# One scatter of full rows per expert block, and a closing sum that takes two slots of full rows at a time with its stores held back

**Trace summary.** How to read it: one execution, slowest core, us unless ns; L and a number is a source line. 1 busy time by engine, 2 the same in 40 slices (tenths; PEclk the granted TensorE clock), 3 DMA queues, 4 the chain that set the end, 5 groups by cost and what they waited for, 6 DMA issues and landing times.

```text
span 2444.4 us, 39783 instructions; the slowest of 8 cores (2409.4 to 2444.4 us)
## 1 busy us (share of the span) xinstructions
PE 2094.5 (86%) x12717; PEld 1204.2 (49%) x12905; DVE 940.9 (38%) x2004; ACT 977.7 (40%) x1949; POOL 548.0 (22%) x645
## 2 busy tenths in 40 slices
PE   3679799988898899888997899898998998888790
PEld 3445446644564457444654466445644574444340
DVE  7614342333324332434243423342243424342187
ACT  6614444353434443444344444444353434442000
POOL 0112222222222222222222122222222222222100
PEclk9889999999999999999999999999999999998895
DMA  8899999999999999999999999999999999999999
GB/s 281 196 187 176 181 172 179 172 178 175 181 180 182 180 170 178 176 183 181 168 178 179 180 182 174 183 179 178 180 184 176 179 179 182 182 181 235 250 294 309
DMA packets 107928, 466.64 MB, mean 191 GB/s; under 512 B 49744, under 2 KB 52432, under 8 KB 78160
## 3 DMA queue, kind: packets, MB, share of 16 engines
q0 software_dynamic: 92304, 386.20, 89.6%
q1 hardware_dynamic: 10256, 63.97, 8.1%
q10 hardware_dynamic: 5168, 13.92, 1.5%
HBM read 1371.56 MB, written 82.31 MB: 595 GB/s over the span
## 4 chain that ended last, share of the span: by engine, by line
PE 60%; DMA 24%; DVE 5%; issue 4%; ACT 3%; DVEq 2%; ACTq 1%; POOL 0%; SPq 0%; POOLq 0%
PE PM L620 21%; DMA ring<-wall 18%; PE PA L540 12%; PE PM L642 11%; PE PM L508 8%; DMA y4b<-y_scr 3%; DMA wend<-watt 2%; PE PM L599 1%; PE PA L560 1%; DVE resid L1176 1%; PE PA L575 1%; PE PA L558 1%; DMA ring<-wall,widx 1%; ACT sl L756 1%; PE PA L516 1%
## 5 line engine op out<-in xcount | busy, mean ns | idle before, releaser
L620 PE MATMUL PM<-ring,xT 128*128 128x384 bf16 x4096 | 729.2, 333 | 61.2 <-DMA ring<-wall 50.3
L620 PEld LDWEIGHTS PM<-ring,xT 128*128 128x128 bf16 x4096 | 403.6, 100 | 345.3 <-issue 93.4
L642 PE MATMUL PM<-ring,hT 128*128 128x512 bf16 x1465 | 384.7, 414 | 56.0 <-DVE hT L1265 22.0
L1289 POOL DMA_INDIRECT ring<-wall,widx x192 | 196.2, 1022 | 750.9 <-PE PM L620 365.2
L540 PE MATMUL PA<-xnT,wring 128*128 128x512 bf16 x1495 | 342.7, 379 | 2.2 <-issue 0.2
L754 ACT ACTIVATE sl<-gs 128x192 f32<-128x192 f32 x256 | 92.9, 363 | 592.7 <-DVE gs L1142 568.2
L642 PEld LDWEIGHTS PM<-ring,hT 128*128 128x128 bf16 x1536 | 156.6, 104 | 251.9 <-issue 117.7
L1149 DVE TENSOR_TENSOR gs<-gs,sl 128x192 f32<-128x192 f32 x256 | 91.6, 358 | 419.4 <-ACT sl L758 380.2
L1142 DVE TENSOR_SCALAR gs<-PM 128x192 f32<-128x192 f32 x256 | 91.2, 356 | 414.5 <-PE PM L620 402.4
L1283 POOL DMA_DIRECT2D ring<-wall x190 | 107.1, 564 | 631.3 <-PE PM L642 293.8
L540 PEld LDWEIGHTS PA<-xnT,wring 128*128 128x128 bf16 x1536 | 150.2, 98 | 178.4 <-issue 0.6
(11 more groups left out here) (148 smaller groups left out, 1986.8 us busy)
## 6 DMA issues: line engine op xcount, KB each, us to landing
ring<-wall POOLq DMA_DIRECT2D x190, 1536.0 KB
y4b<-y_scr SPq DMA_DIRECT2D x15, 2048.0 KB, 19.3
wring<-watt POOLq DMA_DIRECT2D x56, 512.0 KB
xstage<-x_tiles SPq DMA_DIRECT2D x16, 1024.0 KB, 19.4
resid<-x_tiles SPq DMA_DIRECT2D x1, 8192.0 KB, 49.9
out<-resid ACTq DMA_DIRECT2D x15, 512.0 KB, 20.1
xn_scr<-xn_tmp ACTq DMA_DIRECT2D x8, 512.0 KB, 27.5
wend<-watt POOLq DMA_DIRECT2D x8, 512.0 KB, 38.0
```

What stands on the lines that cost most here:

```text
L620: mm = tensor.matmul(out=PM[bank][:, 0:384], lhsT=xT[b % 2][:, k * P:(k + 1) * P], rhs=buf[:, k * 384:(k + 1) * 384], start=(k == 0), stop ...
L642: mm = tensor.matmul(out=PM[bank][:], lhsT=hT[:, j * P:(j + 1) * P], rhs=buf[:, j * 1024 + c * 512: j * 1024 + (c + 1) * 512], start=(j == ...
L1289: gpsimd.indirect_dma_start(out=ring[n % NR][:], out_offset=None, in_=wall_d[:], in_offset=bass.IndirectOffsetOnAxis(ap=widx[:, i * 33 + e ...
```

**Starting point.**

| what | number |
|---|---|
| median time, 3 runs | 2446.39 us |
| time of the profiled execution | 2446.01 us |
| its span on the slowest core (core 0) | 2444.4 us |
| spans of the 8 cores | 2409.4 to 2444.4 us |
| busy PE / DVE / ACT / POOL | 86% / 38% / 40% / 22% |
| mean busy share of the 16 DMA engines | 99% in nearly all slices |
| GB/s moved, slices 10 to 35 of 40 | 168 to 185 |
| GB/s moved, last four slices (61 us each) | 235, 250, 294, 309 |
| GpSimd's queue (q0) | 92304 packets, 386.20 MB, 89.6% of the DMA engines' time |
| chain that ended last | PE 60%, DMA 24%; of lines, ring<-wall DMA 18%, y4b<-y_scr DMA 3% |

**Task.**

```python
x = L0_attn_x                                   # (4, 2048, 2048) f32
xn = _layernorm(x)
# attention: 16 heads of 128, causal, rope and rms norm on q and k
qkv = einsum('btc,oc->bto', xn, W_qkv); ...
attn = softmax(where(causal, (q @ k^T) * scale, -1e9)) @ v
a = einsum('btc,oc->bto', attn, W_o)
# experts: 32, top 4 of a softmax router, weights made to sum to 1
g, u = split(einsum('TD,EDF->TEF', xn, gate_up_proj), 2)     # F = 2 * 768
y = einsum('TEF,EFD->TED', u * silu(g), down_proj)
moe = (y * router_weights[..., None]).sum(axis=1)
return x + a + moe
```

**Modification.** The two half-row scratch tensors become one, with rows of 8192 bytes; the two `yb` tiles become one of 2048 columns at the same place, with one semaphore, so a block has one scatter, issued after its second DN step, and the first copy of the next block waits for it. At the end a step `s` takes token tile `s // 2` and two of its four slots, in full rows (still 2 MB a load, 16 KB contiguous in a partition), where it took a half of the columns of all four slots. The sums begin at W tile 9. Stores are 1 MB, one a token tile (the last one in two parts), and each waits until load `min(2 * tb + 10, 15)` has landed.

```diff
-    y4_d = [nc.dram_tensor(f"y4_scr{i}", [4 * TOWN, D // 2], F32) for i in range(2)]
+    y4_d = nc.dram_tensor("y4_scr", [4 * TOWN, D], F32)
...
-    yb = [at(f"yb{i}", [P, D // 2], F32, M0 + 8192 + i * 4096) for i in range(2)]
+    yb = at("yb", [P, D], F32, M0 + 8192)
...
         if b >= 1:
-            scalar.wait_ge(y_sc[i], 16 * b)
-        scalar.copy(out=yb[i][:, 0:512], in_=PM[bank][:]).then_inc(m_free[bank], 1)
+            scalar.wait_ge(y_sc, 16 * b)
+        scalar.copy(out=yb[:, i * 1024:i * 1024 + 512], in_=PM[bank][:]).then_inc(m_free[bank], 1)
...
-        for s in range(2 * NT):
-            half, tb = s // NT, s % NT
-            scalar.wait_ge(cmb_dve, s + 1)
-            a_read(scalar, "W", 2 * half, tb)
-            a_read(scalar, "W", 2 * half + 1, tb)
-            parts = ((0, 1024),) if s < 2 * NT - 1 else ((0, 512), (512, 512))
-            for c0, n in parts:
-                if c0:
-                    scalar.wait_ge(cmb_dve, s + 2)
-                c0 += half * 1024
+        for tb in range(NT):
+            for og in range(4):
+                a_read(scalar, "W", og, tb)
+            s = min(2 * tb + 10, 2 * NT - 1)
+            scalar.wait_ge(y4_in[s % 3], 16 * (s // 3 + 1))
+            for half in range(1 if tb < NT - 1 else 2):
+                c0, n = half * (D // 2), D if tb < NT - 1 else D // 2
+                scalar.wait_ge(cmb_dve, 2 * tb + 2 + half)
                 scalar.dma_start(out=out_d[tb][:, c0:c0 + n],
                                  in_=resid[:, tb * D + c0:tb * D + c0 + n]).then_inc(out_st, 16)
...
     def dve_sum(vector, s):
-        half, tb = s // NT, s % NT
+        tb, pair = s // 2, s % 2
         vector.wait_ge(y4_in[s % 3], 16 * (s // 3 + 1))
-        cols = slice(tb * D + half * 1024, tb * D + half * 1024 + 1024)
-        for j in range(4):
-            vector.drain()
-            add = vector.scalar_tensor_tensor(...)
-        add.then_inc(cmb_dve, 1)
+        for c0, n in ((0, D),) if s < 2 * NT - 1 else ((0, D // 2), (D // 2, D // 2)):
+            cols = slice(tb * D + c0, tb * D + c0 + n)
+            for j in (2 * pair, 2 * pair + 1):
+                vector.drain()
+                add = vector.scalar_tensor_tensor(out=resid[:, cols],
+                                                  in0=y4b[s % 3][:, (j % 2) * D + c0:(j % 2) * D + c0 + n],
+                                                  scalar=w4[:, 4 * tb + j:4 * tb + j + 1], in1=resid[:, cols],
+                                                  op0=ALU.mult, op1=ALU.add)
+            add.then_inc(cmb_dve, 1)
...
-                if u * NT + v >= 10 and v % 2 == 1:
+                if u * NT + v >= 8 and v % 2 == 1:
                     dve_sum(vector, sums)
...
-    def scatter_y(gpsimd, b, i):
-        m_read(gpsimd, "DN", b, 2 * i)
-        m_read(gpsimd, "DN", b, 2 * i + 1)
+    def scatter_y(gpsimd, b):
+        for c in range(4):
+            m_read(gpsimd, "DN", b, c)
         gpsimd.indirect_dma_start(
-            out=y4_d[i][:], out_offset=bass.IndirectOffsetOnAxis(ap=tabS[:, NB + b:NB + b + 1], axis=0),
-            in_=yb[i][:], in_offset=None,
-            bounds_check=bound[4 * TOWN], oob_is_err=False).then_inc(y_sc[i], 16)
+            out=y4_d[:], out_offset=bass.IndirectOffsetOnAxis(ap=tabS[:, NB + b:NB + b + 1], axis=0),
+            in_=yb[:], in_offset=None,
+            bounds_check=bound[4 * TOWN], oob_is_err=False).then_inc(y_sc, 16)
...
-                if kind == "DN":
-                    late = (u, v)
+                if (kind, v) == ("DN", 1):
+                    late = u
...
-        sync.wait_ge(y_sc[0], 16 * NB)
+        sync.wait_ge(y_sc, 16 * NB)
         for s in range(2 * NT):
-            half, tb = s // NT, s % NT
-            if s == 2:
-                sync.wait_ge(y_sc[1], 16 * NB)
+            tb, pair = s // 2, s % 2
             if s >= 3:
                 sync.wait_ge(cmb_dve, s - 2)
-            rows = y4_d[half][:].rearrange("(n p j) f -> n p (j f)", p=P, j=4)[tb]
...
+            rows = y4_d[:].rearrange("(n p j) f -> n p (j f)", p=P, j=4)[tb]
+            sync.dma_start(out=y4b[s % 3][:], in_=rows[:, pair * 2 * D:(pair + 1) * 2 * D]).then_inc(y4_in[s % 3], 16)
```

More of the change, by code:

```diff
@@ L350, in build_nc @@
     silu_act = sem("silu_act")
-    y_sc = [sem("y_sc0"), sem("y_sc1")]
+    y_sc = sem("y_sc")
     y4_in = [sem(f"y4_in{i}") for i in range(3)]
-    y_tail = [sem(f"y_tail{j}") for j in range(4)]
     we_in = [sem(f"we_in{i}") for i in range(7)]
@@ L872, in run_scalar @@
                 act_dn(scalar, u, v)
-        for s in range(2 * NT):
-            half, tb = s // NT, s % NT
-            scalar.wait_ge(cmb_dve, s + 1)
-            a_read(scalar, "W", 2 * half, tb)
-            a_read(scalar, "W", 2 * half + 1, tb)
-            parts = ((0, 1024),) if s < 2 * NT - 1 else ((0, 512), (512, 512))
-            for c0, n in parts:
-                if c0:
-                    scalar.wait_ge(cmb_dve, s + 2)
-                c0 += half * 1024
+        for tb in range(NT):
[6 more added lines that the diff above has]
+                scalar.wait_ge(cmb_dve, 2 * tb + 2 + half)
                 scalar.dma_start(out=out_d[tb][:, c0:c0 + n],
                                  in_=resid[:, tb * D + c0:tb * D + c0 + n]).then_inc(out_st, 16)
-        scalar.wait_ge(out_st, 16 * (2 * NT + 1))
+        scalar.wait_ge(out_st, 16 * (NT + 1))
     def v3(t, n=32):
@@ L1157, in dve_dn @@
         if b >= 1:
-            vector.wait_ge(y_sc[i], 16 * b)
-        vector.tensor_copy(out=yb[i][:, 512:1024], in_=PM[bank][:]).then_inc(m_free[bank], 1)
+            vector.wait_ge(y_sc, 16 * b)
+        vector.tensor_copy(out=yb[:, i * 1024 + 512:(i + 1) * 1024], in_=PM[bank][:]).then_inc(m_free[bank], 1)
     def dve_w(vector, og, tb):
@@ L1170, in dve_sum @@
     def dve_sum(vector, s):
-        half, tb = s // NT, s % NT
+        tb, pair = s // 2, s % 2
         vector.wait_ge(y4_in[s % 3], 16 * (s // 3 + 1))
-        cols = slice(tb * D + half * 1024, tb * D + half * 1024 + 1024)
-        for j in range(4):
-            vector.drain()
-            add = vector.scalar_tensor_tensor(out=resid[:, cols], in0=y4b[s % 3][:, j * 1024:(j + 1) * 1024],
-                                              scalar=w4[:, 4 * tb + j:4 * tb + j + 1], in1=resid[:, cols],
-                                              op0=ALU.mult, op1=ALU.add)
-        add.then_inc(cmb_dve, 1)
[L1181 to L1193, removed]
+        for c0, n in ((0, D),) if s < 2 * NT - 1 else ((0, D // 2), (D // 2, D // 2)):
[7 more added lines that the diff above has]
+            add.then_inc(cmb_dve, 1)
     def run_vector(vector):
@@ L1267, in run_vector @@
                 dve_dn(vector, u, v)
-        for s in range(sums, 2 * NT - 1):
+        for s in range(sums, 2 * NT):
             dve_sum(vector, s)
-        dve_last_sum(vector)
     bound = {}
@@ L1344, in run_gpsimd @@
             if late is not None and kind not in ("TX", "HT"):
-                scatter_y(gpsimd, late[0], late[1])
-                if late == (NB - 1, 1):
+                scatter_y(gpsimd, late)
+                if late == NB - 1:
                     for j in range(4, 11):
```

**After the run.** Run time went down by 0.86%.

The changed kernel takes 2425.14 us, the median of 6 runs (2420.23 to 2430.20), against 2446.59 us for the kernel before in the same rounds. The ratio is 0.9914, with a 95% interval of 0.9895 to 0.9932: 21 us faster.

What follows compares the result with a forecast made beforehand. Weight loads were taken to bound the expert stretch, and loads of expert rows the last 120 us. From 2446.4 us, +3 in the expert stretch and -17 at the end gave 2432 us, range 2414 to 2452.

Steps and rivals of the forecast that it cites:

- The end, forecast at -17 us: Last 120 us: earlier sums -7, faster loads -20, later stores +8, net -19 us, taken as -17 for the larger last pieces.
- The expert stretch, forecast at +3 us: Expert stretch: first copies wait for the whole scatter of the block before, short waits in many blocks, mostly absorbed: +3 us.
- Seven microseconds from the earlier start: Closing stretch: the first sum goes two W tiles earlier, each some 3.4 us of matmul: -7 us.
- The load part runs about 20 us faster: Closing stretch: loads no longer share the queues with stores, so the load part runs faster, about -20 us.
- The stores behind the last load cost 8 us: Kernel's end: 5 MB of stores follow the last load, about 13 us at 380 GB/s, some 5 under the last sums: +8 us.
- The half that was argued from the trace: Expert stretch: with one yb, a block's first copy waits for the whole previous scatter; short waits, mostly absorbed: +3 us.
- the rival that put 64 us on it: Expert stretch: scatter waits stop ScalarE, VectorE and attention matmuls, 1 us in each of 64 blocks: 2493 us; slower given 0.14.
- the step that took 64 scatters of GpSimd as off the path: Expert stretch: 64 scatters of about 1.03 us on GpSimd go, off the path; 4096 fewer, larger packets counted as 0.

**Why the prediction was right in its direction and range, and where its steps failed.**

The prediction said 2432 us (2414 to 2452), 14 us faster, from -17 us at the end and +3 us in the expert stretch. Measured were 2425.14 us, 21 us faster. The direction and the range held, by two errors that partly cancel: the end gave less than forecast, and the expert stretch gained where a loss was forecast. In the profiles, cut at the issue of the last scatter, the end went from 183.5 to 172.9 us and what lies ahead of it from 2246.2 to 2238.0 us.

**The end, forecast at -17 us: the right cause, too large.** The reordered end is the larger part of the gain. The profiles give it 10.6 us. With nothing but the scatters put back at their old places, two of 4096-byte rows a block, the kernel still was 14.4 us under the kernel before (2463.6 against 2478.0 us, ratio 0.9923), two thirds of the gain on that chip. Part of it is the holding back of the stores: with stores issued at once, all else as changed, the gain was 13.2 us and not 21 or 22, and a closing load took 19.2 us to land again, where it takes 16.6 us in the changed kernel and 19.3 before. The intervals of the two ratios overlap (0.9918 to 0.9960 and 0.9895 to 0.9932, on different chips), and the profiles give the holding only 3 to 4 us of the end (178.4 against 175.3 and 174.3 us), so it is worth between 3 and 8 us. A buffer is reloaded only when its sum is done, so a slower load lengthens every turn of that circle once the W additions are through. The stores need no turn of it.

**"Seven microseconds from the earlier start": the place was right, the value too high.** The first sum did come 7.3 us sooner (51.6 instead of 58.9 us after the last scatter). With the start put back the kernel was still 18.6 us under the kernel before, so the start is worth about 3 us by the medians and 2 to 4 us by the last sum in the traces. The rest is lost to other waits of the stretch.

**"The load part runs about 20 us faster": mis-sized.** From first to last sum it went from 119.4 to 108.9 us, 10.5 us and not 20. The prediction let all of the 8.4 MB of stores be absent and the loads speed up in full. But VectorE's W additions wait for matmuls (25.9 us in 11 places on core 0) while there are W tiles, and a faster load does not end those waits.

**"The stores behind the last load cost 8 us": right.** The time from the last sum to the end grew from 5.2 to 12.4 us, 7.2 us. The rate of 380 GB/s in that sum was assumed; on the slowest core 14.8 us passed from the last landing to the end, where the sum had 13.

**The expert stretch, forecast at +3 us: wrong in sign.** The half that was argued from the trace held: the copies wait for the whole scatter of the block before, 79 to 127 us a core in place of 6.2 us, and no loss came of it; the rival that put 64 us on it did not come. What failed is the step that took 64 scatters of GpSimd as off the path and counted nothing else for where the scatters stand. On one chip two scatters at their old places cost 7.9 us against the changed kernel by the medians (7.2 us with a standard error of 1.8 by the means, 7 us in the mean span of all cores); on another, two scatters at the place of the one cost nothing (2442.7 against 2443.8 us). By their ratios to the kernel before these two forms are alike (0.9923 and 0.9917), so the 7 us rest on the changed kernel run beside each. Fewer issues are not it either: one empty scatter more in every block left the time at 2454.1 us beside 2455.7. So the gain hangs on the first half's scatter no longer being issued between the ring loads that follow the block's two down pieces, but together with the second half's behind them. Where it shows is TensorE's wait for ring loads: 68.7 us in the mean of the cores with two scatters at their old places, 60.4 us in the changed kernel on the same chip, and 51.5 against 45.3 us between the kernel before and the changed one. Why it shows there is open. GpSimd's waits for copies do not explain it: at the scatters they are 7.1 us before and 7.5 us after on core 0, and the rows that put 52 us of ring loads down to a copy are waits for a matmul, of which a copy can account for 0.5 us at most in each of some nine loads a core. When the first half's bytes enter the queue and which copy waits for them changed together and were not told apart.

The Trainium skill, in "DMA: Bandwidth & Descriptors", section Specifications, gives 512 bytes as the least transfer for line rate, so rows of 4096 and of 8192 bytes should be alike. The scatters agree: with either row size the kernel took the same (2442.7 and 2443.8 us). The closing loads nearly agree: a packet of 4096 bytes took 213 ns, and one of 16384 bytes 814 ns in the kernel before, which is 204 ns for a quarter of it (means of eight cores, the first on a slower chip). Yet with 4096-byte pieces the stretch from the last scatter to the end was 194.8 us against 183.5 us, and a load landed in 23.7 us instead of 19.3 while a store landed in 10.1 us instead of 20.1. The 5% of packet time do not explain that. It looks as if the loads lost their share of the engines to the stores, which was not tested. The same page, section Issuing engines are not separate DMA queues, says that transfers started by different engines run on the same DMA engines and interleave. The trace agrees by the loads' 19.2 us with ScalarE's stores beside them and 16.6 us without.

The parts: held stores 3 to 8 us, earlier start 2 to 4 us, place of the scatter 7 to 8 us, of 21 us. The rest, from 1 to 9 us, is in no run, the order by pairs of slots and the larger stores among it. What was not tried: a second full yb, to take the scatter waits away with one scatter a block, since the 8 KB for it are not free.

**What to carry to other kernels.**

Where a stretch is a circle of load, compute and reload with few buffers, let the transfers that nothing waits for stand back until the last load has landed: a load took 16.6 us in place of 19.3 here, and only 7 us of the stores stood out at the end. On a queue that carries the weight loads, the place of every other transfer counts, and not only its bytes: half a block's rows scattered between two weight loads cost 7 us here that no row of busy time showed, while TensorE's waits for those loads did. Before a row of waits is made a cause, look in the program for what the instruction waits for: 50 us of ring loads "waiting for a copy" were waits for a matmul. When a change of layout is to be tested in parts, keep the contiguous piece of every other transfer as it was, or the part carries a cost that the whole never had.

**What the runs showed that was not expected.**

Waits of ScalarE and VectorE of 79 to 127 us a core for scatters showed no cost: the kernel with those waits was the faster one, so whatever they cost is less than what came with them. A scatter of 128 indices all out of bounds left only 32 packets in the queue (2048 for 64 of them). And 69 us less of GpSimd's busy time were worth nothing: with two scatters at the place of the one it was busy for 542.6 us again, and the time was that of the changed kernel (2442.7 and 2443.8 us). It is the place of the scatters that counted.
